# A two-layer field-product network: wider products, x split four blocks at once, sums on ScalarE, squares three blocks ahead

### What is the reference?

```
x: (512, 32, 64)                 # batch, fields, depth
z0 = einsum('bhd,bfd->bhfd', x, x)          -> 1024 channels
y0 = relu(w0 @ z0 + b0)          # 128 rows: 64 hidden, 64 direct
z1 = einsum('bhd,bfd->bhfd', y0[:, :64], x) -> 2048 channels
y1 = relu(w1 @ z1 + b1)          # 128 rows, all direct
out = concat([y0[:, 64:], y1], axis=1).sum(-1)   # (512, 192), all float32
```

### What does the change do?

- Layer 1's products are formed in instructions of 2048 columns (all four quarters of the hidden rows for one field group), even groups into PSUM (zb), odd groups into SBUF (za); the rings of these buffers change. The split still goes by halves of 1024 columns; 12 of 16 weight tiles are split instead of 11.
- x and the rest products (xz) are split for four blocks at once on 128 partitions (xq), and the parts are copied by DMA into xs, a ring of eight blocks. The loads into rot16 go; loads into xq come.
- The second layer's sums are taken on ScalarE from PSUM by eight accumulating activations of 64 columns, instead of one activation and a VectorE reduction.
- Squares run three blocks ahead instead of two; the order of steps on every engine is written anew.

The loads of x4 and rot keep their access patterns; the hidden copies too.

```diff
-                def load_rot16():
-                    for row in (F, 3 * F):
-                        sp.dma_start(rot16[row:row + F, n % 2, :],
-                                     x_rows[16:16 + F, cols]).then_inc(s_rot16_in[n % 2], 16)
+            def load_x4(n, past):
+                rows = bass.AP(x_rows.tensor, x_rows.offset, [[0, KK], [N, F], [1, N]])
+                sp.dma_start(x4[:, n % 2, :], rows[:, :, cols_of(n, past)]).then_inc(s_x4_in[n % 2], 16)
+
+            def load_rot(n, j, past, s_in):
+                rows = bass.AP(x_rows.tensor, x_rows.offset + KK * j * N, [[N, KK], [N, F], [1, N]])
+                sp.dma_start(rot[:, n % 2, j, :], rows[:, :, cols_of(n, past)]).then_inc(s_in, 16)
...
+            def load_xq(g, past):
+                if g >= 1:
+                    sp.wait_ge(s_xql, GROUP * g + past)
+                for k, row in enumerate((0, 16)):
+                    for c in range(GROUP):
+                        sp.dma_start(xq[F * c:F * (c + 1), k, :],
+                                     x_rows[row:row + F, bass.ds((GROUP * g + c) * C + C * past, C)]
+                                     ).then_inc(s_xq_in, 16)
+
+            def copy_xs(g, past):
+                if g < 1 or g == GROUPS - 1:
+                    sp.wait_ge(s_xql, GROUP * (g + 1))
+                if g >= 2:
+                    sp.wait_ge(s_xb, UNITS * (GROUP * g - GROUP) + UNITS * past)
+                for c in range(GROUP):
+                    n = GROUP * g + c
+                    rows = slice(F * c, F * (c + 1))
+                    for part, row in ((xqh, 0), (xql, 2 * F)):
+                        for k in range(2):
+                            sp.dma_start(xs[row + F * k:row + F * (k + 1), n % XS_RING, :].bitcast(F32),
+                                         part[rows, k, :].bitcast(F32)).then_inc(s_xs_in[n % XS_RING], 16)
...
         @block.sync
...
             def iteration(b, past):
-                if n + 2 <= LAST:
-                    load(n + 2, past)
-                if n <= LAST:
-                    copy_hidden(n, past)
+                n, m = b + AHEAD, b + SQ_AHEAD
+                if b % GROUP == 0 and 2 <= b // GROUP + 2 < GROUPS:
+                    load_xq(b // GROUP + 2, past)
+                if b % GROUP == 0 and 1 <= b // GROUP + 1 < GROUPS:
+                    copy_xs(b // GROUP + 1, past)
+                if 0 <= n <= LAST:
+                    copy_y0(n, past)
+                if 2 <= m + 2 <= LAST and b >= -SQ_AHEAD:
+                    load(m + 2, past)
...
         @block.gpsimd
...
             def iteration(b, past):
+                m = b + SQ_AHEAD
+                if b >= 1:
+                    low_a(b - 1, 3, past)
+                if SQUARES_DVE <= m <= LAST:
+                    square(m, past)
+                if b >= 0:
+                    low_a(b, 1, past)
+                if b % GROUP == 2 and 1 <= b // GROUP + 2 < GROUPS:
+                    rest(b // GROUP + 2, past)
+                if b % GROUP == 3 and 1 <= b // GROUP + 2 < GROUPS:
+                    xq_low(b // GROUP + 2, past)
+                if NATIVE0 <= m <= LAST:
+                    square_low(m, past)
...
         @block.scalar
...
+            def sum1(b, i, past):
+                act.wait_ge(s_a_used, a_done(b, 3, past))
+                cols = slice(i * D, (i + 1) * D)
+                nc.scalar.activation(y1r[:, cols], y1_of(b)[:, cols], ACT.Relu, bias=bias1[:, :],
+                                     accum_out=sums1[:, bass.ds(b * SB + i + SB * past, 1)]).then_inc(s_sum1, 1)
...
         @block.vector
...
+            def form(b, v, past):
...
+                to = za[:, v // 2] if v % 2 else zb[:, :]
+                fields = xb[:, v % 2].unsqueeze(1).broadcast_to([P, QUARTERS, C])
+                nc.vector.tensor_tensor(to, fields, hid8[:, b % 2], ALU.mult).then_inc(s_m, 1)
```

More of the change, by code:

```diff
@@ L37 @@
 QUARTERS = HID // H
[L38 to L42, removed]
+GROUP = 4
+XS_RING = 2 * GROUP
+SPLIT_TILES = tuple((v, q) for v in (0, 2) for q in range(QUARTERS)) + tuple((v, q) for v in (1, 3) for q in (2, 3))
+WHOLE_TILES = tuple((v, q) for v in (1, 3) for q in (0, 1))
+AHEAD, SQ_AHEAD = 2, 3
 NATIVE0 = 3
@@ L45 @@
 WARM_UP = 6
[L46 to L67, removed]
+FIRST, BODY, TRIPS = 3, 8, 6
 def cin_kernel(nc: bass.Bass, x_rows, w0_near, w0_far, w1_tiles, b0, b1, out):
@@ L74, in cin_kernel @@
     LAST = NB - 1
[L78 to L89, removed]
+    GROUPS = NB // GROUP
     ctx = ExitStack()
@@ L108, in cin_kernel @@
         bias0, bias1 = sb("bias0", [P, 1]), sb("bias1", [P, 1])
[L110 to L121, removed]
+        x4, rot = sb("x4", [P, 2, C]), sb("rot", [P, 2, 4, C])
@@ L147, in cin_kernel @@
         s_first_rot_in = sem("s_first_rot_in")
-        s_rot16_in = [sem("s_rot16_in0"), sem("s_rot16_in1")]
-        s_hid_a_in = [sem("s_hid_a_in0"), sem("s_hid_a_in1")]
-        s_hid_b_in = [sem("s_hid_b_in0"), sem("s_hid_b_in1")]
+        s_hid_in = [sem("s_hid_in0"), sem("s_hid_in1")]
+        s_xq_in = sem("s_xq_in")
+        s_xs_in = [sem(f"s_xs_in{i}") for i in range(XS_RING)]
         s_first_squares = sem("s_first_squares")
[L152 to L158, removed]
+        s_sq, s_sqh, s_sql = sem("s_sq"), sem("s_sqh"), sem("s_sql")
+        s_rest, s_xqh, s_xql = sem("s_rest"), sem("s_xqh"), sem("s_xql")
+        s_y0, s_relu0, s_sum0, s_sum1 = sem("s_y0"), sem("s_relu0"), sem("s_sum0"), sem("s_sum1")
+        s_xb, s_m = sem("s_xb"), sem("s_m")
+        s_bh, s_bl, s_b_used = sem("s_bh"), sem("s_bl"), sem("s_b_used")
+        s_ah, s_al, s_a_used = sem("s_ah"), sem("s_al"), sem("s_a_used")
         s_out = sem("s_out")
         def blocks(eng, iteration):
-            first = HEAD - AHEAD
-            trips = (NB - AHEAD - 2 - first) // BODY
-            for b in range(-AHEAD, first):
+            for b in range(-SQ_AHEAD, FIRST):
                 iteration(b, 0)
-            with eng.Fori(0, trips) as trip:
-                for b in range(first, first + BODY):
+            with eng.Fori(0, TRIPS) as trip:
+                for b in range(FIRST, FIRST + BODY):
                     iteration(b, trip * BODY)
-            for b in range(first + BODY * trips, NB):
+            for b in range(FIRST + BODY * TRIPS, NB):
                 iteration(b, 0)
-        def xb_of(b, v):
-            return xb[:, unit(b, v) % XB_RING]
         def y1_of(b):
@@ L193, in rot_landed, with xs_landed, sq_done, sqh_done @@
             return landed(4, n, past) - 32 * (n % 2 == 0)
[L195 to L201, removed]
+        def xs_landed(n, past):
+            return 64 * (n // XS_RING + 1) + 8 * past
+        def sq_done(m, past):
+            return m + 1 - SQUARES_DVE + past
+        def sqh_done(m, past):
+            return 2 * (m + 1 - NATIVE0) + 2 * past
+        def sql_done(m, past):
+            return m + 1 - NATIVE0 + past
+        def m_done(b, v, past):
+            return UNITS * b + v + 1 + UNITS * past
+        def halves_done(b, v, half, past):
+            return 4 * b + v + half + 1 + 4 * past
+        def b_done(b, v, past):
+            return 2 * b + v // 2 + 1 + 2 * past
+        def a_done(b, v, past):
+            return 2 * b + (v + 1) // 2 + 2 * past
         block = ctx.enter_context(nc.Block())
@@ new lines, in load @@
+            def load(n, past):
+                if n >= 2:
+                    if n - 2 < NATIVE0:
+                        sp.wait_ge(s_y0, n - 1)
+                    else:
+                        sp.wait_ge(s_sql, sql_done(n - 2, past))
+                load_x4(n, past)
+                for j in range(4):
+                    load_rot(n, j, past, s_first_rot_in if n == 0 and j < 2 else s_rot_in[n % 2])
+            def load_xq(g, past):
[6 more added lines that the diff above has]
+                                     ).then_inc(s_xq_in, 16)
@@ L358, in iteration, with rest @@
-            def iteration(b, past):
-                n = b + AHEAD
-                if n < NATIVE0:
-                    if n >= SQUARES_DVE:
-                        square(n, 0)
-                    xz_products(n, 0)
-                    xz_low(n, 0)
-                for name, v in POOL_ORDER:
-                    if name == "low_a":
-                        if v >= 0 and b >= 0:
-                            low_a(b, v, past)
-                        elif v < 0 and b >= 1:
-                            low_a(b - 1, UNITS + v, past)
-                    elif NATIVE0 <= n <= LAST:
-                        steps[name](n, past)
+            def rest(g, past):
+                pool.wait_ge(s_xq_in, 128 * (g + 1) + 32 * past)
+                nc.gpsimd.tensor_tensor(xq[:, 1, :], xq[:, 0, :], xq[:, 1, :], ALU.mult).then_inc(s_rest, GROUP)
@@ new lines, in xq_low, with square @@
+            def xq_low(g, past):
+                pool.wait_ge(s_xqh, GROUP * (g + 1) + past)
```

(150 more changed lines are left out.)

359 lines of the change are left out of this document (85 added, 274 removed).

### What did one profiled run look like?

How to read it: one execution, slowest core, us unless ns; L and a number is a source line. 1 busy time by engine, 2 the same in 40 slices (tenths; PEclk the granted TensorE clock), 3 DMA queues, 4 the chain that set the end, 5 groups by cost and what they waited for, 6 DMA issues and landing times.

```text
span 1177.8 us, 15148 instructions
## 1 busy us (share of the span) xinstructions
PE 1065.0 (90%) x3843; PEld 731.5 (62%) x3843; DVE 962.7 (82%) x853; ACT 748.0 (64%) x1671; POOL 963.4 (82%) x386
## 2 busy tenths in 40 slices
PE   6479989999898998999999898999998998999998
PEld 2246666666666666666666666666665676666665
DVE  2557898888888888888889789888879888889888
ACT  1255676576676676676576576667667667667664
POOL 1177988888988888988888888888888898898872
PEclk8779999999999999999999999999999999999999
DMA  4454565554554555555565455455455455455542
GB/s 128 124 147 128 150 152 136 145 152 133 142 149 136 138 153 135 140 150 134 139 154 147 129 149 146 134 147 150 131 143 152 131 147 148 131 145 154 132 76 47
DMA packets 87395, 162.08 MB, mean 138 GB/s; under 512 B 7880, under 2 KB 9192, under 8 KB 87208
## 3 DMA queue, kind: packets, MB, share of 16 engines
q1 hardware_dynamic: 86296, 161.02, 52.4%
q10 hardware_dynamic: 1040, 0.51, 0.2%
HBM read 93.96 MB, written 0.39 MB: 80 GB/s over the span
## 4 chain that ended last, share of the span: by engine, by line
POOL 48%; issue 17%; SPq 15%; DMA 14%; DVE 3%; POOLq 1%; PE 0%; ACT 0%; ACTq 0%; DVEq 0%
POOL sql L339 18%; POOL rot L323 11%; DMA x<-x_rows 11%; POOL al L352 10%; SPq L215 8%; POOL xz L334 5%; POOL xzs L346 4%; SPq L254 2%; SPq L223 2%; SPq L219 2%; DMA hid<-y0r 2%; DVE bl L544 1%; DVE za L529 1%; DMA za<-w_far 1%; DMA rot<-x_rows 1%
## 5 line engine op out<-in xcount | busy, mean ns | idle before, releaser
L438 ACT ACTIVATE bh<-zb 128x1024 fp32r<-128x1024 f32 x256 | 261.4, 1021 | 368.9 <-DVE zb L538 365.5
L529 DVE TENSOR_TENSOR za<-xb,hid 128x1024 f32<-128x1024 f32 x256 | 311.3, 1216 | 151.8 <-DMA hid<-y0r 151.8
L339 POOL TENSOR_TENSOR sql<-rot,sqh 128x2048 fp32r<-128x2048 f32 x61 | 279.6, 4584 | 104.0 <-ACT sqh L393 104.0
L538 DVE TENSOR_TENSOR zb<-xb,hid 128x1024 f32<-128x1024 f32 x256 | 315.5, 1232 | 14.5 <-DVE bl L544 2.2
L544 DVE TENSOR_TENSOR bl<-zb,bh 128x1024 fp32r<-128x1024 f32 x256 | 312.7, 1221 | 14.7 <-ACT bh L438 13.9
L323 POOL TENSOR_TENSOR rot<-x,rot 128x2048 f32<-128x2048 f32 x62 | 285.7, 4608 | 35.8 <-DMA x<-x_rows 35.3
L649 PE MATMUL y<-za,w1n 128*128 128x512 f32 x640 | 300.6, 600 | 0.0
L352 POOL TENSOR_TENSOR al<-za,ah 128x1024 fp32r<-128x1024 f32 (+1 forms) x128 | 236.2, 1845 | 29.4 <-ACT ah L431 20.3
L629 PE MATMUL y<-bh,w1h 128*128 128x512 f32 x512 | 228.6, 447 | 0.0
L629 PE MATMUL y<-bh,w1l 128*128 128x512 f32 x512 | 203.9, 398 | 0.0
L649 PEld LDWEIGHTS y<-za,w1n 128*128 128x128 f32 x640 | 124.0, 194 | 106.8 <-issue 91.9
(11 more groups left out here) (48 smaller groups left out, 1133.1 us busy)
## 6 DMA issues: line engine op xcount, KB each, us to landing
rot<-x_rows SPq DMA_DIRECT2D x256, 256.0 KB
hid<-y0r SPq DMA_DIRECT2D x256, 256.0 KB, 7.0
x<-x_rows SPq DMA_DIRECT2D x64, 256.0 KB
rot<-x_rows SPq DMA_DIRECT2D x128, 64.0 KB, 8.2
za<-w_tiles SPq DMA_DIRECT2D x1, 1024.0 KB, 8.6
za<-w_near ACTq DMA_DIRECT2D x1, 256.0 KB, 3.0
out<-sums SPq DMA_DIRECT2D x1, 256.0 KB, 2.0
za<-w_far ACTq DMA_DIRECT2D x1, 192.0 KB, 4.2
```

Source lines behind the costliest of these rows:

```text
L339: done(nc.gpsimd.tensor_tensor(sql[:, n % SQ_RING], rot[:, n % 2], sqh[:, n % SQ_RING], ALU.subtract), s_square_low, splits0_done(n, past))
L438: nc.scalar.activation(bh[:, unit(b, v) % B_RING], zb_of(b, v), ACT.Copy).then_inc(s_b_high, 1)
L529: nc.vector.tensor_tensor(za[:, u % Z_RING], fields, hid8[:, b % HID_RING, 0:2, :], ALU.mult).then_inc(s_a, 1)
L538: nc.vector.tensor_tensor(zb_of(b, v), fields, hid8[:, b % HID_RING, 2:4, :], ALU.mult).then_inc(s_b, 1)
```

### How long did it take before?

| what | value |
|---|---|
| time, median of 3 runs | 1178.48 us (1177.35 to 1180.92) |
| the profiled execution's own time | 1179.82 us |
| its span in the trace | 1177.8 us |
| TensorE matmul busy | 1065.0 us (90%) |
| VectorE busy | 962.7 us (82%) |
| ScalarE busy | 748.0 us (64%) |
| GpSimd busy | 963.4 us (82%) |
| DMA moved | 162.08 MB, mean 138 GB/s |
| packets of the one large queue | 52.4% of the time of 16 DMA engines |
| the chain that ended last | GpSimd 48%, issue 17%, SyncE's queue 15%, DMA 14%, VectorE 3% |

### What did the forecast say?

The prediction took four DMA engines, always busy with the loads of x_rows, to bound the kernel. It added 54 us for copies and 3 us for the ends to 1178 us: 1235 us, range 1170 to 1285 us.

### What happened to the run time?

Change in run time: +14.3%.

The changed kernel takes 1348.78 us (median; 1346.21 to 1351.94), the kernel before 1178.59 us beside it: 1.1434 times as long, 95% interval 1.141 to 1.1459. That is 170 us more. The profiled execution has a span of 1347.4 us.

What follows compares the result with a forecast made beforehand.

Steps and rivals of the forecast that it cites:

- what bounds the kernel before: Transfers: four of 16 DMA engines, always busy with loads of x_rows, set the block's pace of about 17.4 us.
- the term for the added bytes: DMA transfers: four added 64 KB copies into xs cost about 0.9 us a block, 54 us over about 60 blocks.
- the ends: Prologue waits for xs behind both first loads, and the tail is a block longer: together about 0 to 10 us.
- the faster products: Engine savings lie off the path: GpSimd about 15.5 to 14.9 us a block, VectorE 15.0 to about 14.1.
- the issue of the added transfers: SyncE: held up by a full queue, a free issue taking about 0.6 us; no time charged for issuing the added transfers.

Runs made afterwards that it cites:

- the spread with two buffers: Changed kernel with its 24 small transfers spread 8, 8, 4, 4 over four blocks and two buffers for xqh and xql: 1302.53 us on SyncE, 1258.42 us from ScalarE's queue.

### Why was the prediction wrong?

**The main cause, outright.** The change gives SyncE 24 small transfers per four blocks where it had eight, and puts them in a row. SyncE issues them one after the other at 0.6 to 0.77 us each, with a quarter of the bytes as with all: 16.3 us in a row. The loads of the next blocks stand behind them in SyncE's program; GpSimd's squares wait for these loads, 13.8 us in one block of four. With the transfers taken out the kernel took 1203.8 us instead of 1348.8; with the same transfers issued from ScalarE's queue, spread over the blocks, 1258.4 us; and the old kernel with nothing but 18 tiny loads added in every third block rose from 1180.6 to 1332.0 us.

The 170 us add up from the runs so: 24 us from 1180 to 1203.8 (the new order, with no small transfers); 55 us from there to 1258.4 (the transfers, off SyncE); 44 us to 1302.5 (the same spread, but on SyncE); 46 us to 1348.8 (all 24 in a row, and single buffers). The last two, 90 us, come of putting the transfers on SyncE. Not all of it need be the time of the issue: spread on SyncE, the transfers also made SyncE wait 34.8 us in all for TensorE to free a place in xs. The single buffers cost the changed kernel no wait: its ScalarE never waited for the copies out of xqh.

A lower clock accounts for little of it, as far as TensorE's busy time shows. TensorE's granted clock averages 0.915 after the change against 0.970 before. It is 0.50 (1.2 GHz) from 616 to 622 us, after TensorE had all but stood still from 612 to 618 us. But its busy time in all grows by 28 us only (1065.0 to 1093.4), 61 more matmuls included. What the clock adds to each stall was not measured by itself.

**Right: what bounds the kernel before.** The prediction read a DMA share of 0.26, which no 2 us stretch read undercut, as four engines of 16, always busy with the loads of x_rows. In stretches of 0.5 us the share is below 0.24 in 5 of 792. With loads of half the columns the old kernel took 1076.8 us, 103 us less. The Trainium skill, in "DMA: Bandwidth & Descriptors", section "Why a DMA increments its semaphore by 16 and not by 1", says that the number of engines is the largest up to 16 that divides the slowest dimension of both sides that isn't 1. The source of these loads has 4 there and their tile 128, which makes four engines; the 0.26 of the trace agrees.

**Right in size, in part by luck: the term for the added bytes.** The prediction charged 0.9 us a block, 54 us in all, for four copies a block, and took the two small loads a block to cost what those of the kernel before cost. With SyncE out of the way the transfers cost 55 us, and about 49 of them go with the bytes. But that is the price of all six, since the run without small transfers lacks the two loads as well. By bytes four of six would be 33 to 37 us (an estimate from these two numbers). For the same reason the 24 us of the new order are rather too few, as the kernel before has its two small loads; no run took out the copies alone.

**Right in kind, short in size: the ends.** Start and end were put at 0 to 10 us together, the faster products at nothing. Without the small transfers the new order starts 8 us later, ends 8 us longer, and gains nothing in pace (17.69 against 17.56 us a block).

**The step that failed.** The prediction put the issue of the added transfers at nothing. It wrote that "SyncE issues back to back and is held up by a full queue", with about 0.6 us for a free issue, and so took SyncE to be a mere follower of the DMA engines: whatever it issues, it only waits for them. It had counted four more transfers a block (six small ones for two), and charged their bytes but not their issue, nor that they stand in a row ahead of the loads. Six times 0.6 us is 3.6 us of SyncE a block, and the 24 of four blocks took 16.3 us. With a quarter of their bytes and the row left as it was nothing changed (1354.4 us). The share shows there that the loads in flight had drained some 10 to 13 us after the last of them was issued, and fell to 0.11: the four engines that set the pace had nothing to do until the row was over. A resource that is always busy stays the bound only as long as the one that feeds it keeps its queue filled.

**A theory of these runs that fell too.** At first the place of the row was blamed, but putting it behind the loads instead of ahead of them brought only 22 us (1326.4 us). The row then stood ahead of the next block's loads, 14.1 us late. Rows of eight on SyncE brought 46 us, not all: the load of the trace was still 7.6 us late. A load may be issued only when its one of two rot buffers is free, so there is no far lead to eat up; that this is why the shorter rows cost is argued from the program and not shown by a run.

How much of a late load each block can hide was not measured by itself. One bound is known: without the small transfers the hidden copies, which the new order puts ahead of the loads, made most loads 3.4 to 6.8 us late, and the pace was still 17.69 us. Not measured either was the spread with a single buffer on ScalarE's queue, so the 44 and 46 us hold for the spread with two buffers.

### What carries over to other kernels?

Count the transfers as well as their bytes: SyncE, which issues in program order, paid some 0.6 us for each here, of 16 KB or of 64 KB, and everything behind it in its program waited. Before you add transfers to a queue, look whether the loads that set the pace are in the same queue, and how long the work in flight lasts; move the small ones to the queue of an engine that is waiting anyway. Look at the DMA share as a number of engines: 0.26 that hardly ever falls is four of 16, a bound that the page's mean of 52.4% hides.

### What did the runs show of the hardware?

- SyncE took 1.22 or 1.23 us for two copies of 64 KB and for two of 16 KB, and 11.05 us for 18 loads of 16 KB. ScalarE's queue took 0.51 us for the first copy of one block.
- The Trainium skill, "DMA: Bandwidth & Descriptors", section "Issuing engines are not separate DMA queues", says that issuing from several engines only saves the time on the sequencer, "which is usually small relative to the DMA itself". That the bytes still count on the other queue agrees: with three quarters of them 36.7 us went. "Usually small" does not hold here: the issue of a small copy (0.6 us) is a fair part of its 2.6 us to landing, large loads stood behind it on SyncE, and moving the spread transfers to ScalarE's queue saved 44 us.
- A cut to a quarter of the bytes gained nothing where the issue set the pace (1354.4 against 1348.8 us) and 36.7 us where the DMA engines did (1221.7 against 1258.4 us): the same edit measures which of the two binds.
